# A bidirectional state-space scan on one core: the projection bank's timetable set one pair later from du on

## The chip, the cores and the metric

One core of one Trainium2 chip. The metric is the device time of one launch in microseconds (us); the shown number is the median of three timed runs. Engines: PE is the matrix engine (TensorE), DVE the vector engine, ACT the scalar (activation) engine, POOL the GpSimd engine, SP the engine whose queue issues the DMAs.

## The reference, cut to what matters

Two layers run one after the other. The first sends an image batch `x` (8, 64, 128, 128) through a Mamba block along the rows and through another along the columns, each forward and reversed in time. The second is a residual block of two 3x3 convolutions. The change touches the first alone:

```
xz = seq @ in_w.T;  x, z = split(xz)
x = silu(causal_conv(x))                       # u
B, C, dt = split(x @ xp_w.T)
delta = softplus(dt @ dt_w.T + dt_b);  A = -exp(A_log)
h[t] = exp(delta[t] * A) * h[t-1] + (delta[t] * x[t]) * B[t]     # 128 channels x 16 states
y[t] = sum_states(h[t] * C[t]) + x[t] * D
out = (y * silu(z)) @ out_w.T                  # forward and reversed, added
```

## The kernel before, in words

`scan_stage` does the state-space part. It cuts the work into 256 tiles of 8 sequences and each tile into two **units** (h = 0 and h = 1) of 4 sequences, so there are 512 units, handled in an unrolled loop of 12 units. Each unit holds 128 channels x 16 states, in 16 **pairs** (q = 0 to 15); a pair is a [128, 1024] image of which one half is the forward direction (FWD), the other the reversed one (REV).

Per unit and pair q the engines do this, each in its own order, held together by semaphores:

- POOL, `make_drive` (L781), writes `drive` = du x B for pair q+3 while DVE is at pair q. The ring of `drive` has four places, so POOL can't pass DVE by more.
- ACT, `make_decay` (L580, L584), writes `decay` = exp(delta x A) for pair q+2 into one of three PSUM places (`PLACE`), so it has to wait until the pair three before has given up its place: until DVE's read (L727) if DVE reads that pair, or only until DVE's scans if POOL does. In the first case a short copy (L580) zeroes some columns first, since DVE's scan wrote its states there.
- DVE runs two scans (L714), FWD and REV; between them it reads the pair before (L727, state x C) unless that pair is one of `BY_POOL` = (1, 4, 7, 10, 13), which POOL reads (L794). Pair 15 is shared (L791).
- PE sums four pairs' reads over the states into `y_bank` (`sum_row`, L445): the sums are listed at q = 4, 8, 12 and, for the last four pairs, at q = 0 of the next unit.

Beside this, the projections for the units to come go through a single PSUM bank, `p_bank`, one step after the other. `STEPS` lists them in order: kind, direction, which unit ahead, the pair at which PE fills the bank, and the pair at which ACT takes it. PE and ACT work through the steps as they come to that pair in their own order. The kinds: `ds` (PE adds the four parts of softplus, L422; ACT copies them to `e_one`, L542; then DVE's `make_du`, L693, reads the bank too), `bc` (B and C, L414, L539), `x` (causal convolution, L399, L530), `z` (L405; ACT runs the silu over `u`, L546, then over z, L629, with two loads of a function table), `dt` (L409, taken twice, `e_abs` L534 and `vpos` L535), `out` (output projection, L427, L640). A bank is filled when the step before has been taken; a `ds` bank is given back by DVE's `make_du`. `DU` says at which pair DVE does that. `SOFTPLUS` puts the four parts of softplus (L552, L558, L561, L565) behind ACT's steps at pairs 12 to 15. `GATE` (pair 4) and `UD` (pair 5) are DVE's gating (L736) and PE's addition of x D (L432).

The lines that hold the order:

```
# ACT, at each pair q
make_decay(U, h, cur, q + AHEAD)               # AHEAD = 2; first
for s, use, before, _ in rows:
    if s.act == q: take(s, ...)                # then the step of the bank
for at, part in SOFTPLUS:
    if at == q: softplus(U + 2, part, ...)     # then softplus
# PE, at each pair q
for s, _, before, _ in rows:
    if s.pe == q: fill(s, before, ...)
if q in GATHER: sum_row(U, GATHER.index(q))    # GATHER = (4, 8, 12)
# DVE, at each pair q, behind scan FWD, read of q - 1, scan REV and the gate
if s.kind == "ds" and DU[s.d] == q: make_du(1 - h, s.d, before + 1)
```

SP stores `du`, `delta` and B, C of the next unit to DRAM as they are made, and loads them back spread over the partitions (`du_rep`, `delta_rep`, `b_rep`, `c_rep`), in an order of its own with waits on the engines' counts. Behind `scan_stage` come group norm, the convolutions and the end (the last 2,475 us of the span).

Of the kernel before, what the change touches and what calls it, by code (L numbers as in the profile page):

```python
# [29 lines left out]
FWD, REV = 0, 1  # L30
# [61 lines left out]
class Step:  # L92
# [3 lines left out]
    def __init__(self, kind, d, of, pe, act):  # L96
# [2 lines left out]
        self.taken = 2 if kind == "ds" else 1  # L99


STEPS = [Step("ds", FWD, 1, 0, 2), Step("ds", REV, 1, 3, 5), Step("bc", 0, 1, 6, 6),
         Step("x", FWD, 2, 6, 7), Step("x", REV, 2, 7, 8), Step("z", 0, 1, 8, 9),
         Step("dt", FWD, 2, 9, 10), Step("dt", REV, 2, 10, 11), Step("out", 0, -1, 12, 13)]
SOFTPLUS = ((12, 0), (13, 1), (14, 2), (15, 3))
DU = {FWD: 2, REV: 5}
GATE, UD = 4, 5


# [5 lines left out]
FIRST_USES, FIRST_TAKEN = 12, 15  # L115
USES, TAKEN = len(STEPS), sum(s.taken for s in STEPS)


def plan(h, nxt):

    if nxt is not None:
        return STEPS
    return [s for s in STEPS if s.of < (2, 1)[h]]


def numbered(i, h, nxt):


    uses, taken = FIRST_USES + 2 * USES * i, FIRST_TAKEN + 2 * TAKEN * i
    rows = []  # L130
    for g in range(h + 1):
        rows = []
        for s in plan(g, nxt):
            rows.append((s, uses + 1, taken, taken + s.taken))
            uses, taken = uses + 1, taken + s.taken
    return rows


def scan_stage(nc, xs, rec, weights, consts, spill):

    with ExitStack() as ctx:
# [525 lines left out]
        def _(dve):  # L667
# [22 lines left out]
            def make_du(h, d, copied):  # L690

                dve.wait_ge(s_evac, copied)
                nc.vector.tensor_tensor(e_log[:, px(d)], p_bank[:, :], u[h][:, px(d)],  # L693
                                        ALU.mult).then_inc(s_evac, 1)
# [52 lines left out]
            def body(i, prev, cur, nxt):  # L747
                for U, h, w_prev, w_next, w_next2 in units(i, prev, cur, nxt):
                    for q in range(PAIRS):
# [10 lines left out]
                        for s, _, before, _ in numbered(i, h, nxt):  # L760
                            if s.kind == "ds" and DU[s.d] == q:
                                make_du(1 - h, s.d, before + 1)
# [632 lines left out]
```

## Time and profile before

| | |
|---|---|
| timed runs | median 28339.8 us (28336.45 to 28341.01) |
| profiled execution | 28328.42 us, its span 28326.5 us |
| busy share of the span | DVE 92%, POOL 90%, PE 64%, ACT 60% |
| 512 units of `scan_stage` | POOL's first and last read of a pair 15 start at 132.9 and 25850.8 us of the span |

The chain that ended last, as the page gives it, covers only the last microseconds, so the pace of the units is read from the lists of waits and the timelines. Times of a timeline are microseconds from the start of the span. Instructions of one engine follow each other closely and their records overlap by some hundredths, so distances are taken from start to start. In the groups below a unit of h = 0 begins at 10048.27 and one of h = 1 at 10098.62.

### The profile page before, as it was taken

How to read it: one execution, taken by the hardware profiler on the slowest of the kernel's cores; microseconds unless marked ns; L12 is line 12 of the kernel's file. 1: busy time of each engine (PE TensorE's matmuls, PEld its weight loads, DVE VectorE, ACT ScalarE, POOL GpSimd, SP SyncE). 2: the span in 40 equal slices, each digit the busy share in tenths (PEclk: the TensorE clock that was granted, in tenths of full speed). 3: DMA queues.
4: the chain of work that ended last, by engine and by line, in shares of the span. 5: the costliest groups of instructions: out<-in, count | busy, mean ns of one | idle time of the engine just before them, and what ended most of it. 6: DMA issues, size and time to landing. Idle time of an engine off the chain costs nothing. (4 is left out here: it accounts for less than half of the span.)

```text
span 28326.5 us, 285110 instructions
## 1 busy us (share of the span) xinstructions
PE 18128.9 (64%) x62778; PEld 5308.2 (19%) x62778; DVE 25923.5 (92%) x24083; ACT 16975.7 (60%) x23653; POOL 25540.9 (90%) x11268
## 2 busy tenths in 40 slices
PE   6666666666666666666666666666666666663383
PEld 1111111111111111111111111111111111110141
DVE  8999999999999999999999999999999999996211
ACT  5666666666666666666666666666666666663132
POOL 8999999999999999999999999999999999994000
PEclk8888888878888888888888888888888888886696
DMA  5555555555555555555555555555555555557757
GB/s 187 198 199 200 199 200 199 198 198 200 198 198 198 198 198 199 198 199 198 201 200 198 198 199 199 198 199 198 198 199 198 199 198 200 199 199 185 152 119 177
DMA packets 1896823, 5506.87 MB, mean 194 GB/s; under 512 B 346354, under 2 KB 610306, under 8 KB 1882258
## 3 DMA queue, kind: packets, MB, share of 16 engines
q1 hardware_dynamic: 1894792, 5485.39, 57.7%
q8 instruction: 592, 9.70, 0.1%
q14 instruction: 1439, 11.79, 0.1%
HBM read 4678.99 MB, written 805.60 MB: 194 GB/s over the span
## 5 line engine op out<-in xcount | busy, mean ns | idle before, releaser
L781 POOL TENSOR_TENSOR drive<-du_rep,b_rep 128x1024 f32<-128x1024 f32 x8192 | 19145.8, 2368 | 307.5 <-DVE state L714 176.8
L714 DVE TENSOR_TENSOR_SCAN decay<-decay,drive 128x512 f32<-128x512 f32 x10752 | 12622.8, 1212 | 128.7 <-POOL drive L781 53.1
L584 ACT ACTIVATE decay<-delta_rep,a_neg 128x1016 f32<-128x1016 f32 x8192 | 8993.6, 1106 | 591.0 <-DMA delta_rep<-delta_spread 451.0
L445 PE MATMUL y_bank<-read,sel_f 128*32 128x512 f32 x32768 | 5368.9, 786 | 2015.0 <-DVE gated L736 1800.5
L727 DVE TENSOR_TENSOR read<-decay,c_rep 128x1024 f32<-128x1024 f32 (+1 forms) x5632 | 6491.6, 1153 | 0.0
L714 DVE TENSOR_TENSOR_SCAN state<-decay,drive 128x512 f32<-128x512 f32 x5120 | 6162.9, 1204 | 0.2 <-ACT decay L584 0.2
L794 POOL TENSOR_TENSOR read<-state,c_rep 128x1024 f32<-128x1024 f32 x2560 | 6053.2, 2365 | 0.1
L580 ACT COPY decay<-zeros 128x8 f32<-128x8 f32 x5632 | 946.5, 168 | 6923.9 <-DVE read L727 6877.8
L422 PE MATMUL p_bank<-e_one,sel_f 128*128 128x512 f32 x2048 | 1601.7, 874 | 2818.9 <-ACT e_one L565 2641.0
L399 PE MATMUL p_bank<-xt,taps 128*128 128x512 f32 x4096 | 2090.2, 632 | 989.8 <-ACT u L530 514.0
L409 PE MATMUL p_bank<-u,to_dt 128*128 128x512 f32 x2048 | 1517.0, 831 | 1868.4 <-ACT vpos L535 1250.9
L445 PEld LDWEIGHTS y_bank<-read,sel_f 128*32 128x32 f32 x32768 | 1062.1, 130 | 5877.1 <-issue 5260.3
L422 PE MATMUL p_bank<-e_abs,sel_f 128*128 128x512 f32 x2048 | 1468.2, 810 | 0.0
L427 PE MATMUL p_bank<-gated,out_t 128*64 128x512 f32 x1026 | 996.6, 1074 | 692.6 <-ACT vpos L535 691.7
L432 PE MATMUL y_bank<-u,d_diag 128*128 128x512 f32 x2048 | 1263.0, 747 | 0.0
L422 PE MATMUL p_bank<-e_log,sel_f 128*128 128x512 f32 x2048 | 1245.4, 694 | 0.0
L399 PEld LDWEIGHTS p_bank<-xt,taps 128*128 128x128 f32 x4096 | 702.1, 191 | 2401.5 <-issue 962.4
L422 PEld LDWEIGHTS p_bank<-e_one,sel_f 128*128 128x128 f32 x2048 | 393.2, 240 | 3982.9 <-ACT e_one L565 3306.7
L530 ACT ACTIVATE u<-p_bank,cols 128x512 f32<-128x512 f32 x1024 | 696.1, 680 | 703.5 <-PE p_bank L399 703.4
L1175 PE MATMUL c_acc<-c_img,w_conv 64*64 64x512 f32 x9216 | 1006.6, 596 | 158.8 <-ACT c_img L1194 62.1
L422 PE MATMUL p_bank<-vpos,sel_f 128*128 128x512 f32 x2048 | 1086.6, 613 | 0.0
L1234 DVE BATCH_NORM_STATS2 c_stats<-c_out 128x512 f32 (+1 forms) x256 | 177.7, 694 | 939.8 <-ACT c_out L1207 939.8
(92 smaller groups left out, 14508.4 us busy)
## 6 DMA issues: line engine op xcount, KB each, us to landing
du_rep<-du_spread SPq DMA_DIRECT2D x2048, 512.0 KB, 6.2
delta_rep<-delta_spread SPq DMA_DIRECT2D x2048, 512.0 KB, 5.6
b_rep<-bc_spread SPq DMA_DIRECT2D x2048, 512.0 KB, 7.6
c_rep<-bc_spread SPq DMA_DIRECT2D x2048, 512.0 KB, 4.3
du_spread<-e_log SPq DMA_DIRECT2D x512, 512.0 KB, 2.7
delta_spread<-e_one SPq DMA_DIRECT2D x512, 512.0 KB, 3.6
xt<-in_xs SPq DMA_DIRECT2D x1024, 128.0 KB, 3.5
bc_spread<-bc SPq DMA_DIRECT2D x1024, 64.0 KB, 1.6
```

The costliest lines, as they stand in the source:

```text
L399: mm = nc.tensor.matmul(p_bank[:, :], taps[s][:, 2 * d + m, :], xt[:, :, offs[m]:offs[m] + SIDE], start=(m == 0), stop=(m == 1))
L409: nc.tensor.matmul(p_bank[:, :], to_dt[s][:, :], u[:, px(d)], start=True, stop=True).then_inc(s_proj, 1)
L422: mm = nc.tensor.matmul(p_bank[:, :], eye, part[:, px(d)], start=(n == 0), stop=(n == 3))
L427: nc.tensor.matmul(p_bank[0:CH, :], out_t[s][:, :], gated[:, :], start=True, stop=True).then_inc(s_proj, 1)
L432: mm = nc.tensor.matmul(y_bank[:, :], d_diag[s][:, :], u[h][:, px(d)], start=False, stop=False, skip_group_check=True)
L445: mm = nc.tensor.matmul(y_bank[32 * j:32 * j + 32, :], gather, read[:, (ROW * m + j) % READ_RING, px(d)], start=(m == 0 and d == FWD), sto ...
L584: nc.scalar.activation(inner(place[:, :]), inner(delta_rep[:, j, :]), ACT.Exp, scale=a_neg[s][:, ROW * j + m:ROW * j + m + 1]).then_inc(s_ ...
L714: nc.vector.tensor_tensor_scan(to[:, ::step], decay[PLACE[h][q]][:, px(d)][:, ::step], drive[:, q % DRIVE_RING, px(d)][:, ::step], 0.0, AL ...
L727: nc.vector.tensor_tensor(read[:, q % READ_RING, part], decay[PLACE[h][q]][:, part], c_rep[:, m, part], ALU.mult).then_inc(s_read_v, 1)
L781: nc.gpsimd.tensor_tensor(drive[:, q % DRIVE_RING, :], du_rep[h][:, j, :], b_rep[:, m, :], ALU.mult).then_inc(s_drive, 1)
L794: nc.gpsimd.tensor_tensor(read[:, q % READ_RING, :], state[:, (NG * h + pool_before(q)) % STATE_RING, :], c_rep[:, m, :], ALU.mult).then_i ...
L1175: mm = nc.tensor.matmul(acc[m % 4][h][64 * e:64 * e + 64, :], w[half, t, :], img[n][half, y:y + 4, dx:dx + SIDE], start=(t == 0), stop=(t ...
```

## The change

From `ds` REV on, every step is filled and taken one pair later, and DVE does both its `make_du` one pair later (3 and 6 for 2 and 5). `ds` FWD keeps its pairs (filled at 0, taken at 2). `SOFTPLUS`, `GATHER`, `GATE` and `UD` stay. In each engine's order this moves: on PE, the sum listed at q = 8 now stands ahead of z, and the sum listed at q = 12 ahead of out; on ACT, each take from `ds` REV on stands behind one more decay, `dt` REV shares pair 12 with the first part of softplus, and out shares pair 14 with the third.

```
-STEPS = [Step("ds", FWD, 1, 0, 2), Step("ds", REV, 1, 3, 5), Step("bc", 0, 1, 6, 6),
-         Step("x", FWD, 2, 6, 7), Step("x", REV, 2, 7, 8), Step("z", 0, 1, 8, 9),
-         Step("dt", FWD, 2, 9, 10), Step("dt", REV, 2, 10, 11), Step("out", 0, -1, 12, 13)]
+STEPS = [Step("ds", FWD, 1, 0, 2), Step("ds", REV, 1, 4, 6), Step("bc", 0, 1, 7, 7),
+         Step("x", FWD, 2, 7, 8), Step("x", REV, 2, 8, 9), Step("z", 0, 1, 9, 10),
+         Step("dt", FWD, 2, 10, 11), Step("dt", REV, 2, 11, 12), Step("out", 0, -1, 13, 14)]
 SOFTPLUS = ((12, 0), (13, 1), (14, 2), (15, 3))
-DU = {FWD: 2, REV: 5}
+DU = {FWD: 3, REV: 6}
```

## Rows read from the trace of the kernel before

**Rows 1.** The page's first part: busy us, share of the span, instructions.

```profile
PE 18128.9 (64%) x62778; PEld 5308.2 (19%) x62778; DVE 25923.5 (92%) x24083; ACT 16975.7 (60%) x23653; POOL 25540.9 (90%) x11268
```

**Rows 2.** Waits (total us, times, longest); POOL's reads of pair 15, first to last start.

```profile
DVE e_log L693 <- ACT e_one L542: 344.8, 237, 28.8
...
POOL drive L781 <- DVE state L714: 176.8, 250, 3.4
...
ACT e_abs L534 <- PE p_bank L409: 464.9, 540, 2.2
...
L791 POOL TENSOR_TENSOR read<-state_half,c_rep x512: 1252/1269/1392, 132.9 to 25850.8; 128x512 f32<-128x512 f32 x171
```

**Rows 3.** Windows, one unit of h = 1: length, busy of PE, PEld, DVE, ACT, POOL.

```profile
10098.62:10148.06 49.44, 33.43 (x104) 9.54 (x104) 49.44 (x47) 29.99 (x44) 49.44 (x23) 0.81 0.61 210
```

**Rows 4.** Timeline of DVE, unit from 10048.27: start, us, instruction [idle before, releaser].

```profile
10056.99 0.69 DVE L693 TENSOR_TENSOR e_log<-p_bank,u 128x512 f32<-128x512 f32 x1 [0.80 <-ACT e_one L542]
...
10068.88 1.21 DVE L727 TENSOR_TENSOR read<-decay,c_rep 128x1024 f32<-128x1024 f32 x1
10070.00 1.22 DVE L714 TENSOR_TENSOR_SCAN decay<-decay,drive 128x512 f32<-128x512 f32 x1
10071.13 1.20 DVE L714 TENSOR_TENSOR_SCAN state<-decay,drive 128x512 f32<-128x512 f32 x1
...
10081.20 1.20 DVE L727 TENSOR_TENSOR read<-decay,c_rep 128x1024 f32<-128x1024 f32 x1
...
10095.79 1.20 DVE L727 TENSOR_TENSOR read<-decay,c_rep 128x1024 f32<-128x1024 f32 x1
```

**Rows 5.** Timeline of ACT in the same unit.

```profile
10056.37 0.59 ACT L542 COPY e_one<-p_bank 128x512 f32<-128x512 f32 x1 [1.27 <-PE p_bank L422]
...
10063.43 2.14 ACT L584 ACTIVATE decay<-delta_rep,a_neg 128x1016 f32<-128x1016 f32 x2
10065.51 0.57 ACT L542 COPY e_one<-p_bank 128x512 f32<-128x512 f32 x1
10070.12 0.17 ACT L580 COPY decay<-zeros 128x8 f32<-128x8 f32 x1 [4.04 <-DVE read L727]
10070.23 1.11 ACT L584 ACTIVATE decay<-delta_rep,a_neg 128x1016 f32<-128x1016 f32 x1
...
10079.18 1.11 ACT L584 ACTIVATE decay<-delta_rep,a_neg 128x1016 f32<-128x1016 f32 x1
...
10084.55 1.11 ACT L584 ACTIVATE decay<-delta_rep,a_neg 128x1016 f32<-128x1016 f32 x1
...
10089.01 0.69 ACT L534 ACTIVATE e_abs<-p_bank,cols 128x512 f32<-128x512 f32 x1 [1.16 <-PE p_bank L409]
...
10090.16 0.18 ACT L580 COPY decay<-zeros 128x8 f32<-128x8 f32 x1
...
10091.30 1.05 ACT L552 ACTIVATE e_abs<-e_abs 128x1024 f32<-128x1024 f32 x1
...
10092.33 1.12 ACT L584 ACTIVATE decay<-delta_rep,a_neg 128x1016 f32<-128x1016 f32 x1
```

**Rows 6.** Timeline of PE: the two fills of dt.

```profile
10083.19 1.12 PE L409 MATMUL p_bank<-u,to_dt 128*128 128x512 f32 x2 [1.89 <-ACT zs L629]
...
10086.90 2.08 PE L409 MATMUL p_bank<-u,to_dt 128*128 128x512 f32 x2 [2.58 <-ACT vpos L535]
```

**Rows 7.** Windows over the dt REV fill in two units; PEclk is third from last.

```profile
10086.90:10088.98 2.08, 2.07 (x2) 0.49 (x2) 2.08 (x3) 0.94 (x1) 2.08 (x2) 0.50 0.96 333
...
10237.43:10238.55 1.12, 1.12 (x2) 0.29 (x2) 1.12 (x3) 0.95 (x1) 1.12 (x1) 1.00 1.02 406
```

**Rows 8.** Timeline of SP's queue: the loads of B for the next unit.

```profile
10076.42 1.40 SPq L310 DMA_DIRECT2D b_rep<-bc_spread  x2
```

**Rows 9.** The page's DMA issues: KB each, median us from issue to landing.

```profile
b_rep<-bc_spread SPq DMA_DIRECT2D x2048, 512.0 KB, 7.6
```

**Rows 10.** Timeline of POOL: drives of pair 15 and of the next unit's 0 and 1.

```profile
10088.53 7.01 POOL L781 TENSOR_TENSOR drive<-du_rep,b_rep 128x1024 f32<-128x1024 f32 x3
```

## The prediction

> **What bounds the kernel now.** I began with the page's first part [rows 1]: DVE and POOL are both busy for nine tenths of the span, PE and ACT for less than two thirds. So the pace is set by DVE or POOL, and by what they wait for. The list of waits [rows 2] says which of the two: POOL stands 176.8 us for DVE's scans, and DVE stands 344.8 us, in 237 waits, for ACT's `e_one`, which is the wait of `make_du`. The longest of these (28.8) I count to the start, ahead of the units; 316.0 us / 512 = 0.617 us per unit remain. The window over one unit of h = 1 [rows 3] shows DVE without idle time: 49.44 us. POOL's own work is 25540.9 / 512 = 49.88 us per unit [rows 1]. A unit takes 50.33 us now (POOL's reads of pair 15 run from 132.9 to 25850.8, 511 units apart [rows 2]). So DVE's own 49.44 lies just under POOL's 49.88, and with its waits it lies above; 50.33 - 49.44 - 0.617 = 0.27 us per unit are other waits, which I leave as they are. POOL then waits for DVE, and every further microsecond in which DVE stands still is paid in full. The timelines of one unit [rows 4, 5] give the durations for the sums below.
>
> **What the change removes.** `make_du` FWD moves from pair 2 to pair 3, while ACT still takes the bank at its pair 2. In the unit shown DVE waited 0.80 us for it, and went on 0.03 us after ACT's copy had ended (10056.37 + 0.59 = 10056.96; du at 10056.99) [rows 4, 5]. Pair 3 has two scans and a read, some 3.4 us by their starts (one 1.13, one 1.12, the read 1.12 [rows 4]), against 316.0 / 236 = 1.3 us for a mean wait. ACT's last part of softplus, which this bank waits for, comes up to about a microsecond later than now (out shares its pair with part 2), and still fits. I take the whole wait as gone: -0.617 us per unit.
>
> **What it adds, first place: `make_du` REV.** Before, ACT took this bank at its pair 5, behind the decay of pair 7. That decay's place came from pair 4, which POOL reads, so ACT needed no read of DVE, and `e_one` was ready long before DVE asked: it ended at 10065.51 + 0.57 = 10066.08 [rows 5], a microsecond before DVE came to it (some 10067.1: the read at 10068.88 less a scan of 1.13 and `make_du`'s own 0.6). After, ACT takes it at its pair 6, behind the decay of pair 8. That decay's place comes from pair 5, which DVE reads, and DVE does this read inside pair 6. The waiting row shows it: 4.04 us for DVE's read, ended by the read that began at 10068.88 [rows 4, 5]. So, per unit of either parity:
> - DVE, from the read's start: scan REV of pair 6 at 10070.00, free for `make_du` at 10071.13.
> - ACT: decay of pair 8 at 10070.23, end 10071.34; `e_one` behind two decays ended 10066.08 - (10063.43 + 2.14) = 0.51 after the last decay's end [rows 5], so here at 10071.85; 0.03 more until DVE goes on: 10071.88.
>
> DVE stands still for 10071.88 - 10071.13 = 0.75 us, where it had a microsecond in hand. ACT can't be earlier, since its decay hangs on DVE's own read just before. If PE were late it would be more, but its fill of this bank starts at the end of pair 3 and ACT comes at pair 6. I take +0.75 in every unit.
>
> **Second place: scan FWD of pair 15.** The dear step on ACT is z: silu over `u`, a table load ahead of it and one behind. It stands between two decays, and those two now start 5.37 us apart (10079.18, 10084.55 [rows 5]). Before, they were decays 11 and 12. After, they are decays 12 and 13, one pair nearer to the end of the unit, and `dt` REV comes to stand on top of softplus part 0 ahead of decay 15. I lay ACT's pieces in the new order from the start of decay 12, which itself hangs on DVE's read of pair 9 (start 10081.20; a decay starts 10070.23 - 10068.88 = 1.35 later, so 10082.55):
> - to decay 13: 5.37, less the zeroing copy that a place read by POOL doesn't need (10070.12 to 10070.23, 0.11): 5.26
> - to `e_abs` REV, with decay 13, the takes of `dt` FWD, decay 14 and PE's fill in between: 10089.01 - 10084.55 = 4.46
> - through both takes of `dt` REV, to softplus part 0: 10090.16 - 10089.01 = 1.15
> - to decay 15: 10092.33 - 10091.30 = 1.03, and its length 1.12
>
> Sum 13.02, and 0.03 until DVE goes on: 13.05 [all rows 5]. DVE wants decay 15 when it starts scan FWD of pair 15, which is one scan (1.13) before its read of pair 14 at 10095.79 [rows 4]: 10094.66, or 12.11 after decay 12's start. So DVE stands still for 0.94 us. By the same sum decay 13 is ready at 6.40 after the start of decay 12, where DVE needs it at about 6.5: just in time. Decay 14 also is in time.
>
> This second wait hangs on how long PE takes for `dt` REV. In the unit shown it is 2.08 us at a granted clock of 0.50 (1.2 GHz), in another unit 1.12 us at 1.00 (2.4 GHz) [rows 6, 7]. At 1.12 the `e_abs` REV comes 0.96 sooner, the sum is 12.09 instead of 13.05, and DVE doesn't wait at all. How often was it slow before? ACT's wait for this fill is 464.9 us in all [rows 2], 0.91 per unit, against 1.16 where the fill ran slowly [rows 5]: at most 0.78 of the units. After, PE has the sum of row 1 ahead of z, not behind it, so PE's last work before `dt` FWD ends earlier (by about 1.5 us, an estimate from ACT's order above), and its idle time there grows from 1.89 [rows 6] to over 3. In the unit shown an idle time of 1.89, 1.12 us of work and another 2.58 idle sufficed for the low clock [rows 6, 7]. I take the slow fill in all units: +0.94.
> The Trainium skill speaks to this too: "TensorE: Matmul & The Clock Gate", section "What's actually happening", says that the throttled state is the default and that activity releases it. Less activity ahead of the fill then means the low clock, which gives 28,890 us; the share of slow fills read from the rows of before (0.78) would give 28,783.
>
> **What else moves.** PE: bc, x, z, dt one pair later, still each ready by the time ACT has made the decay ahead of it, and the sums for rows 1 and 2 come at about the same time as now. SP: its queue waits for `make_du` REV and bc in order, so the stores of du and delta, the four loads of du and the first loads of B issue some 3 to 4 us later. B's second load is issued at 10076.42 + 1.40 = 10077.8, lands 7.6 later [rows 8, 9], at 10085.4, with the delay 10089.4; POOL wants the first at its drive of the next pair 0, at 10088.53 + 7.01 / 3 = 10090.9 [rows 10], and that drive itself moves back with DVE. So the transfers stay hidden, with 1.5 us in hand or more; if that cover went, each us late would stop POOL, which has some pairs' lead over DVE. POOL gets no work and no new wait that matters: it only waits longer for DVE.
>
> **Sum.** Per unit -0.617 + 0.75 + 0.94 = +1.073 us; DVE then needs 49.44 + 1.69 + 0.27 = 51.40 for a unit, well above POOL's 49.88. Times 512: +549 us. From the profiled execution's 28,328.4 us: 28,878. The median of the runs shown (28,339.8) is 11 us above that execution, so 28,890 as a timed median.
>
> **Rivals.**
> - The dt fill runs at the high clock, only `make_du` REV waits: -0.617 + 0.75 = +0.13 per unit, +68 us: 28,408. For it: the row at 1.12 us. Against it: three in four units were slow before, and PE idles more ahead of it now. Chance 0.1.
> - Faster: ACT has the REV bank copied by the time DVE asks, say because the decay of pair 8 isn't held by DVE's read. Then the FWD wait is gone and nothing takes its place until POOL's 49.88 bounds the unit. DVE would need 49.44 + 0.27 = 49.71, so POOL bounds, some 49.9 against 50.33 now: -0.43 per unit, -220 us: 28,120. It decides when the take ends 0.75 us sooner than in my sum. Against it: the 4.04 us wait that ends with the read [rows 5]. Chance 0.06.
> - Slower still: a third wait, most likely at decay 13, where my sum has about 0.1 us in hand. If PE's z, now behind a sum of reads that itself waits for POOL's read of pair 7, came 0.5 us late for ACT, both decay 13 and decay 15 would come 0.5 later, +0.4 and +0.5: +0.9 per unit, 29,350. Chance 0.12 for more than 29,000.
>
> **How the numbers follow.** The forecast (both waits) has 0.72, with its own range 28,770 (slow fills as often as before, 28,783) to 29,000. Between the unknown's ends the time runs from 28,408 to 28,890, and I keep the lower one in the range: 28,400 to 29,000 holds the forecast and the first rival. A change under 0.2% (57 us) can't be told from none here. Faster 0.06, same 0.05 (the lower half of the first rival), slower 0.89.
>
> **What would show it.** Right: DVE's waits for `e_one` in all 512 units at some 0.75, at the REV step; DVE waiting for ACT's `decay` some 0.9 per unit, ahead of pair 15, some 480 us in all against next to nothing; POOL's wait for DVE's scans growing to several hundred us; units of about 51.4 us; the `dt` REV fill at 2.1 us throughout. Wrong: no wait of DVE at pair 6, a dt fill of 1.1 us, or POOL waiting for `b_rep` or `du_rep`.

## The result, and the profile after

The changed kernel takes 29,091.35 us (median of four runs, 29,089.67 to 29,098.15) against 28,339.68 for the kernel before in the same session: a ratio of 1.0266, 95% interval 1.0248 to 1.0284. It is slower, as forecast, but by 752 us where I had 549, and it lies 91 us above the upper end of the range (29,000). The profiled execution has a span of 29,087.8 us, 761.3 more than before.

The page's first part (busy us, share, instructions) answers to [rows 1]:

```profile
PE 18428.2 (63%) x62778; PEld 5542.3 (19%) x62778; DVE 26033.1 (89%) x24083; ACT 16947.9 (58%) x23653; POOL 25546.4 (88%) x11268
```

The work is the same, instruction for instruction; DVE and POOL are busy for a smaller share of a longer span. The list of waits (total us, times, longest) answers to [rows 2]:

```profile
DVE decay L714 <- ACT decay L584: 620.3, 548, 23.7
DVE e_log L693 <- ACT e_one L542: 364.7, 513, 26.1
...
DVE state L714 <- ACT decay L584: 127.2, 103, 2.1
...
ACT u L530 <- PE p_bank L399: 2053.9, 1024, 6.0
...
ACT e_abs L534 <- PE p_bank L409: 548.8, 514, 2.2
...
POOL drive L781 <- DVE state L714: 893.3, 667, 4.9
POOL drive L781 <- DMA b_rep<-bc_spread: 74.9, 1, 74.9
```

In the kernel before, ACT's wait for the fills of x was:

```profile
ACT u L530 <- PE p_bank L399: 703.4, 643, 6.3
```

How to read it: DVE's scans of a pair that DVE itself reads write `decay`, those of a pair that POOL reads write `state`. Sorted by pair in the trace, the first row is pair 15 (510 waits, 506.9 us) and, 38 times, pair 0; the third is pair 13 (82 waits, 121.7 us) and, 21 times with some 0.26 us each, pair 1. `e_log` is `make_du`: 513 waits, two ahead of the units (26.1 and 4.4 us) and one in each of the 511 units that prepare another. POOL waits for DVE five times as long as before, and for B only once, at the start. ACT's waits for the loads of `delta` fell from 451.0 to 31.4 us. So the later transfers brought no wait that shows.

The timeline of DVE in one unit of h = 0 (from 10663.44) shows all three waits, at pair 6, at pair 13 and at pair 15:

```profile
10685.91 0.69 DVE L693 TENSOR_TENSOR e_log<-p_bank,u 128x512 f32<-128x512 f32 x1 [0.65 <-ACT e_one L542]
...
10696.60 1.20 DVE L727 TENSOR_TENSOR read<-decay,c_rep 128x1024 f32<-128x1024 f32 x1
...
10706.29 1.22 DVE L714 TENSOR_TENSOR_SCAN state<-decay,drive 128x512 f32<-128x512 f32 x1 [1.76 <-ACT decay L584]
...
10713.00 1.23 DVE L714 TENSOR_TENSOR_SCAN decay<-decay,drive 128x512 f32<-128x512 f32 x1 [1.01 <-ACT decay L584]
```

Instructions of DVE that follow without a wait overlap by some 0.09 us in the records (a scan lasts 1.22 and the next begins 1.13 later [rows 4]), and a wait also costs this overlap: 0.65 recorded is 0.74 lost, 1.01 is 1.10.

ACT in the same unit, at pair 6 and then from the takes of x on, answers to [rows 5]:

```profile
10684.15 0.17 ACT L580 COPY decay<-zeros 128x8 f32<-128x8 f32 x1 [3.95 <-DVE read L727]
10684.26 1.11 ACT L584 ACTIVATE decay<-delta_rep,a_neg 128x1016 f32<-128x1016 f32 x1
10685.30 0.58 ACT L542 COPY e_one<-p_bank 128x512 f32<-128x512 f32 x1
...
10699.10 0.69 ACT L530 ACTIVATE u<-p_bank,cols 128x512 f32<-128x512 f32 x1 [2.77 <-PE p_bank L399]
10699.69 0.17 ACT L580 COPY decay<-zeros 128x8 f32<-128x8 f32 x1
10699.78 1.11 ACT L584 ACTIVATE decay<-delta_rep,a_neg 128x1016 f32<-128x1016 f32 x1
...
10705.06 1.11 ACT L584 ACTIVATE decay<-delta_rep,a_neg 128x1016 f32<-128x1016 f32 x1
...
10709.52 0.69 ACT L534 ACTIVATE e_abs<-p_bank,cols 128x512 f32<-128x512 f32 x1 [1.06 <-PE p_bank L409]
10710.10 0.68 ACT L535 ACTIVATE vpos<-p_bank,cols 128x512 f32<-128x512 f32 x1
10710.82 1.06 ACT L552 ACTIVATE e_abs<-e_abs 128x1024 f32<-128x1024 f32 x1
...
10711.87 1.10 ACT L584 ACTIVATE decay<-delta_rep,a_neg 128x1016 f32<-128x1016 f32 x1
```

At pair 6 the decay waits for DVE's read, and `e_one` ends at 10685.88, 0.03 before `make_du`. Further on, decay 12 (10699.78) stands behind the take of x REV, which waited 2.77 us for PE. DVE had read pair 9 at 10696.60, so decay 12 could have begun at 10697.95 and came 1.83 late. Decay 13 (10705.06) and DVE's scan of pair 13 are late by as much.

PE's timeline shows why x came late; first this unit, then the next (h = 1), where there was no wait at pair 13:

```profile
10681.64 1.98 PE L432 MATMUL y_bank<-u,d_diag 128*128 128x512 f32 x4
10686.66 1.92 PE L414 MATMUL p_bank<-u,xp_t 128*32 128x512 f32 x4 [3.03 <-DVE e_log L693]
10690.73 3.77 PE L399 MATMUL p_bank<-xt,taps 128*128 128x512 f32 x4 [2.15 <-ACT bc L539]
10695.28 3.78 PE L399 MATMUL p_bank<-xt,taps 128*128 128x512 f32 x4 [0.78 <-ACT u L530]
...
10703.80 1.12 PE L409 MATMUL p_bank<-u,to_dt 128*128 128x512 f32 x2 [1.34 <-ACT zs L629]
...
10743.82 3.78 PE L399 MATMUL p_bank<-xt,taps 128*128 128x512 f32 x4 [2.95 <-ACT bc L539]
10748.38 1.99 PE L399 MATMUL p_bank<-xt,taps 128*128 128x512 f32 x4 [0.78 <-ACT u L530]
```

And the windows over three of these fills of x, with the granted clock third from last:

```profile
10690.73:10694.50 3.77, 3.77 (x4) 1.17 (x4) 3.77 (x5) 0.88 (x1) 3.77 (x2) 0.50 0.59 175
10695.28:10699.06 3.78, 3.78 (x8) 1.24 (x12) 3.78 (x5) 1.05 (x2) 3.78 (x2) 0.50 0.98 347
10748.38:10750.37 1.99, 1.99 (x8) 0.75 (x12) 1.99 (x3) 1.04 (x2) 1.99 (x2) 1.00 0.84 257
```

A fill of x takes 1.99 us at 1.00 (2.4 GHz) and 3.78 at 0.50 (1.2 GHz). In the kernel before, a fill of x FWD ran at 1.00:

```profile
10072.18:10074.17 1.99, 1.99 (x4) 0.67 (x4) 1.99 (x3) 0.69 (x2) 1.99 (x2) 1.00 0.31 80
```

After, PE idles 3.03 us for `make_du` REV and 2.15 to 2.95 us for ACT's take of bc, with the one fill of bc between them, before it comes to x; the fill of x FWD is then slow in both units shown, and x REV in one of them. Over the whole run PE's idle time for the take of bc grew from 474.4 us (511 times) to 1,429.1 (511), and the one for `make_du` REV ahead of bc from 1.4 us to 1,298.2 (512). Of the 510 units whose fills of x can be followed in the trace, the fill of x FWD ran at 1.00 in 489 before and in none after (the mean granted clock of the fill is 0.8 or less in every one, 0.5 in most), and the fill of x REV was at 0.50 in 21 before and in 82 after. DVE waited for ACT ahead of pair 13 in exactly these 82 units. ACT's wait for the fills of x grew from 703.4 us to 2,053.9.

### The profile page after: what moved, and what is told of

Same layout as the page of the kernel before. It is cut to its first block and busy times, and to the rows that moved or that the text cites. A ratio compares the mean times of both kernels' runs of the same rounds, so it can differ in the third digit from the quotient of the medians.

```text
span 29087.8 us, 285110 instructions
## 1 busy us (share of the span) xinstructions
PE 18428.2 (63%) x62778; PEld 5542.3 (19%) x62778; DVE 26033.1 (89%) x24083; ACT 16947.9 (58%) x23653; POOL 25546.4 (88%) x11268
## 5 line engine op out<-in xcount | busy, mean ns | idle before, releaser
L714 DVE TENSOR_TENSOR_SCAN decay<-decay,drive 128x512 f32<-128x512 f32 x10752 | 12551.0, 1211 | 630.5 <-ACT decay L584 620.3
L714 DVE TENSOR_TENSOR_SCAN state<-decay,drive 128x512 f32<-128x512 f32 x5120 | 6202.2, 1211 | 132.7 <-ACT decay L584 127.2
L445 PE MATMUL y_bank<-read,sel_f 128*32 128x512 f32 x32768 | 4768.0, 707 | 163.0 <-DVE gated L736 125.0
L399 PE MATMUL p_bank<-xt,taps 128*128 128x512 f32 x4096 | 3019.3, 878 | 1829.0 <-ACT bc L539 1429.1
L422 PE MATMUL p_bank<-e_one,sel_f 128*128 128x512 f32 x2048 | 1678.8, 913 | 3792.5 <-ACT e_one L565 2777.7
L409 PE MATMUL p_bank<-u,to_dt 128*128 128x512 f32 x2048 | 1697.6, 923 | 2162.7 <-ACT vpos L535 1211.2
L530 ACT ACTIVATE u<-p_bank,cols 128x512 f32<-128x512 f32 x1024 | 704.8, 688 | 2053.9 <-PE p_bank L399 2053.9
L399 PEld LDWEIGHTS p_bank<-xt,taps 128*128 128x128 f32 x4096 | 975.6, 264 | 3943.4 <-issue 1795.9
L445 PEld LDWEIGHTS y_bank<-read,sel_f 128*32 128x32 f32 x32768 | 976.2, 122 | 3794.7 <-issue 3766.5
L422 PE MATMUL p_bank<-e_abs,sel_f 128*128 128x512 f32 x2048 | 1609.9, 882 | 0.0
L414 PE MATMUL p_bank<-u,xp_t 128*32 128x512 f32 x2048 | 632.7, 700 | 1298.2 <-DVE e_log L693 1298.2
L422 PE MATMUL p_bank<-e_log,sel_f 128*128 128x512 f32 x2048 | 1430.2, 790 | 0.0
L693 DVE TENSOR_TENSOR e_log<-p_bank,u 128x512 f32<-128x512 f32 x1024 | 698.5, 682 | 364.7 <-ACT e_one L542 364.7
```

Source lines behind the costliest of these rows:

```text
L399: mm = nc.tensor.matmul(p_bank[:, :], taps[s][:, 2 * d + m, :], xt[:, :, offs[m]:offs[m] + SIDE], start=(m == 0), stop=(m == 1))
L409: nc.tensor.matmul(p_bank[:, :], to_dt[s][:, :], u[:, px(d)], start=True, stop=True).then_inc(s_proj, 1)
L422: mm = nc.tensor.matmul(p_bank[:, :], eye, part[:, px(d)], start=(n == 0), stop=(n == 3))
L445: mm = nc.tensor.matmul(y_bank[32 * j:32 * j + 32, :], gather, read[:, (ROW * m + j) % READ_RING, px(d)], start=(m == 0 and d == FWD), sto ...
L530: nc.scalar.activation(u[h][:, px(d)], p_bank[:, :], ACT.Identity, bias=cols[s][:, 0:1]).then_inc(s_evac, 1)
L714: nc.vector.tensor_tensor_scan(to[:, ::step], decay[PLACE[h][q]][:, px(d)][:, ::step], drive[:, q % DRIVE_RING, px(d)][:, ::step], 0.0, AL ...
```

## The experiments

Theory A: three waits on ACT's order add up, two from where a take or a part of softplus stands, one from x fills at PE's low clock. Theory B, the rival: PE's low clock alone does it and ACT's order is harmless. Late transfers were a third suspect; the single wait of POOL for B above already speaks against it. The kernel before took 28,329.9 us beside e1 to e4 and 28,333.7 beside e5 to e8, against 28,339.7 beside the changed kernel, so a difference between one of these runs and the changed kernel is uncertain by some 10 us; ratios are to the kernel before beside the run.

**e1, the take of ds REV one pair earlier.**

```
-Step("ds", REV, 1, 4, 6)
+Step("ds", REV, 1, 4, 5)
```

> The changed kernel, with ACT's take of ds REV back at its pair 5 (the fill at 4, make_du REV at 6 and all later steps as changed). Theory A, the order on ACT: make_du REV waits 0.745 us per unit because ACT's take stands behind the decay of pair 8, which stands behind DVE's own read of pair 5; behind the decay of pair 7 it ends at the latest some 4 us before DVE asks. The wait at pair 6 goes, 0.745 x 512 = 381 us: 29,091 - 381 = 28,710 us (28,640 to 28,760, as the later two waits may move a little). Theory B, the rival: TensorE's low clock in the fills of ds REV, x and dt is what costs, and ACT's order is harmless: nothing here makes PE faster, so 29,090 within 60.

Measured 28,908.68 us, 1.0203 of the kernel before (1.0186 to 1.0220): 183 us faster than the changed kernel, half of what A said. Its list of waits:

```profile
DVE decay L714 <- ACT decay L584: 611.4, 544, 23.7
...
DVE state L714 <- ACT decay L584: 308.6, 247, 2.1
DVE e_log L693 <- ACT e_one L542: 32.7, 2, 28.3
```

The wait at pair 6 is gone wholly (the two waits left are ahead of the units), so its cause is shown: the take's place on ACT. It was 332 us recorded, with 511 x 0.09 of overlap 378. But the row of pair 13 grew from 127.2 to 308.6 us, in 144 more units, and took 181 + 144 x 0.09 = 194 us back: 378 - 194 = 184, against 183.6 between the two spans.

**e2, softplus part 0 one pair later.**

```
-SOFTPLUS = ((12, 0), (13, 1), (14, 2), (15, 3))
+SOFTPLUS = ((13, 0), (13, 1), (14, 2), (15, 3))
```

> The changed kernel, with part 0 of softplus one pair later (pair 13, behind decay 15, ahead of part 1); nothing else. Theory A: scan FWD of pair 15 waits 1.09 us per unit since part 0 (1.06 us) stands ahead of decay 15 on ACT. Behind it, decay 15 ends about 12.10 us after decay 12's start, where DVE wants it at 12.13: the wait goes almost wholly, some 1.05 x 512 = 540 us: 28,550 us (28,480 to 28,640). The table loads and the fills of dt stay as slow as they are. Theory B: the slow fill of dt REV alone makes the wait; it is unchanged, so the decay is as late as before for all but the part's own time, and the part moved behind delays the last part of softplus and with it the next unit's first decays by the same 1.06: 29,050 to 29,100.

Measured 28,895.67 us, 1.0200 (1.0182 to 1.0217): 196 us faster, a third of the forecast.

```profile
DVE state L714 <- ACT decay L584: 453.9, 286, 2.1
DVE e_log L693 <- ACT e_one L542: 363.2, 513, 26.2
...
DVE decay L714 <- ACT decay L584: 72.7, 37, 23.6
```

Pair 15's wait is gone, though the dt fill stayed slow (ACT's wait for it is 548.7 us, as in the changed kernel); so B fails here too. Again pair 13 took back much: 326.7 us more. (620.3 - 72.7) + 511 x 0.09 = 594 given, 327 + 183 x 0.09 = 343 taken, 251 in sum; measured were 203 between the spans, and the last 48 I didn't follow.

**e3, `make_du` FWD alone, in the kernel before.**

```
-DU = {FWD: 2, REV: 5}
+DU = {FWD: 3, REV: 5}
```

> The kernel before, with make_du FWD alone moved from pair 2 to pair 3; every fill and take stays as in the kernel before. Theory A: the FWD wait (0.617 us per unit, 316 us) goes and nothing comes in its place, until POOL with 49.88 us per unit is the bound: 28,120 us (28,080 to 28,200). Rival: the wait only moves, since make_du FWD a pair later makes the fill of ds REV late for ACT's pair 5 and so make_du REV waits: 28,340 or above.

Measured 28,165.24 us, 0.9941 (0.9925 to 0.9958), within A's range. The FWD wait is gone, though not wholly for nothing in its place: `make_du` REV now waits in 70 units (60.9 us), as the rival had it, and DVE waits some 82 us for decays 12 and 13. A unit takes 50.01 us (POOL's reads of pair 15 run from 132.7 to 25688.0), close to POOL's own 49.88. The one part of the change that removes a wait is worth 165 us when done alone.

**e4, PE kept at work around the fill of dt FWD.** A zeroed [128, 32] tile `none_t` is added; its products change no sum. The added lines, cut, with the counts written in:

```
+def add_nothing(h, times):
+    for n in range(times):
+        nc.tensor.matmul(y_bank[32 * (n % 4):32 * (n % 4) + 32, :], none_t[:, :], u[1 - h][:, px(FWD)],
+                         start=False, stop=False, tile_position=(0, 32 * (n % 4)), ...)
...
 project_dt(u[h], s.d, w_next2)
+if s.d == FWD: add_nothing(h, 2)
...
 project_z(xt[1 - h], w_next)
+add_nothing(h, 1)
```

> The changed kernel, with products of zero weights added into y_bank on PE in its idle time: one behind the fill of z and two behind the fill of dt FWD (512 columns each; the sums stay as they are), so that PE is at work ahead of the fill of dt REV. If the low clock of that fill is a term of the wait at pair 15, as in my sum: the fill takes 1.12 us at a granted clock of 1.00 instead of 2.07 at 0.50, all of ACT's work behind it comes 0.95 sooner, the wait falls from 1.09 to about 0.15 us per unit: 29,091 - 0.94 x 512 = 28,610 us (28,550 to 28,750). If the wait comes from ACT's own work alone, or the fill stays slow: 29,090, or more by the time that the added products delay a fill.

Measured 28,918.07 us, 1.0206 (1.0189 to 1.0223): 173 us faster than the changed kernel, not 480.

```profile
DVE state L728 <- ACT decay L597: 390.0, 251, 2.1
DVE e_log L707 <- ACT e_one L555: 365.4, 513, 28.3
...
DVE decay L728 <- ACT decay L597: 88.6, 34, 22.7
...
ACT e_abs L547 <- PE p_bank L412: 6.6, 12, 2.2
```

ACT's wait for the fill of dt fell from 548.8 us to 6.6 and the one at pair 15 went (1.5 us in 9 units are left; the rest of the `decay` row is pair 0): the slow fill is one term of that wait, as the prediction had it, and part 0's place is another; either one's removal suffices. Pair 13 took 262.8 us back.

So three removals gave the same picture, and the sums above had all left pair 13 as it was. The next four test it.

**e5, PE kept at work ahead of the fills of x.** The same products, eight behind the addition of x D and eight behind the fill of bc, none elsewhere.

> The changed kernel, with products of zero weights added into y_bank on PE: eight behind the addition of x D and eight behind the fill of bc (the sums stay as they are), so that PE is at work ahead of the two fills of x. Theory A (three waits; the third stands ahead of scan FWD of pair 13 in just those units in which both fills of x run at the low clock): both fills take 2.0 us at a granted clock of 1.00 in nearly all units, the waits at pair 13 (some 0.25 us per unit over both parities, most in units of h = 0) go, those at pairs 6 and 15 stay: 29,091 - 130 = 28,960 us (28,930 to 29,010). If the fills of x have nothing to do with pair 13: 29,090, or above it by what the added products delay a fill.

Measured 28,982.35 us, 1.0229 (1.0212 to 1.0246): 109 us below the changed kernel, 122 between the spans.

```profile
DVE decay L727 <- ACT decay L596: 592.5, 536, 23.0
ACT u L542 <- PE p_bank L402: 585.5, 514, 6.3
...
DVE state L727 <- ACT decay L596: 5.5, 21, 0.3
```

The wait at pair 13 is gone (the 21 waits left are at pair 1), and DVE's waits at pairs 6 and 15 are as they were. Both fills of x ran at 1.00 in all 510 units followed, and PE's idle time for the take of bc fell from 1,429.1 us to 619.5. Nothing was changed here but what PE did before the fills of x, so the low clock of these fills is shown to be the cause of this wait.

**e6, all three taken away** (e1, e2 and e5 together).

> The changed kernel with all three taken away: ACT's take of ds REV at its pair 5, softplus part 0 at pair 13, and the added products ahead of the fills of x. Theory A: no wait is left at pairs 3, 6, 13 and 15, DVE needs 49.44 us and POOL 49.88 per unit, so POOL bounds: 28,150 us (28,090 to 28,250), faster than the kernel before by some 0.6%. If some part of the loss has another cause (late transfers, the sums of reads moved on PE): that part stays, 28,350 or more.

Measured 28,142.94 us, 0.9933 (0.9917 to 0.9950), within the forecast and faster than both kernels.

```profile
DVE state L727 <- ACT decay L596: 106.9, 126, 1.5
...
DVE decay L727 <- ACT decay L596: 71.0, 33, 23.7
DVE e_log L706 <- ACT e_one L554: 30.5, 2, 26.1
...
ACT zs L641 <- PE p_bank L408: 99.6, 105, 1.8
...
PE y_bank L455 <- POOL read L807: 858.6, 495, 9.2
```

With the three waits gone the whole loss is gone, and 191 us of gain are left. What remains in the first row has another cause: 21 of the 126 waits are at pair 1, and the 105 at pair 13 (101.4 us) stand in the very 105 units in which ACT waited for the fill of z. That fill now stands behind a sum of reads which waits for POOL's read, as the prediction's rival of a third wait had it; here the fills of x ran at 1.00 throughout. It costs little in this run: a unit takes 49.94 us (POOL's reads of pair 15 run from 130.4 to 25650.6), close to POOL's own 49.88. The later transfers cost nothing that can be seen.

**e7, e1 and e2 together, without the products.**

> The changed kernel with ACT's take of ds REV at its pair 5 and softplus part 0 at pair 13, without added products. Theory A: the waits at pairs 6 and 15 go (0.745 and 1.09 per unit), and the waits at pair 13 stay or grow, as they did when either of the two was taken away alone (to 0.6 to 0.9 per unit, where half the units had both fills of x slow): 28,300 to 28,600 us, all of what stands above 28,150 at pair 13. If the waits at pair 13 were a consequence of those at pairs 6 or 15: none is left, 28,150.

Measured 28,703.35 us, 1.0131 (1.0114 to 1.0148), above the forecast's upper end by 100.

```profile
ACT u L530 <- PE p_bank L399: 2646.5, 1021, 6.3
DVE state L714 <- ACT decay L584: 660.2, 406, 2.1
```

Pair 13 alone now holds DVE up for 655 us in 385 units (the other 21 waits of the row are at pair 1): it is no consequence of the other two. Between e6 and e7 lie 567 us by the spans and 553 us in this row.

**e8, the later steps alone.** The kernel before with bc to out one pair later, and ds REV and `DU` as they were.

> The kernel before, with the steps from bc to out one pair later as in the change, but ds REV and both make_du where they were (fill 3, take 5, du 2 and 5). Theory A: the wait for make_du FWD stays (0.617 per unit), none comes at make_du REV, and the wait at pair 15 comes (1.09 per unit, 558 us), with the one at pair 13 in those units where PE, idle longer behind the fill of bc, has both fills of x at the low clock (0 to 0.8 per unit, up to 410): 28,890 to 29,300 us. Rival: the loss came with ds REV and make_du alone: 28,340.

Measured 29,388.15 us, 1.0371 (1.0353 to 1.0388), 88 above the forecast's end and slower than the whole change.

```profile
DVE decay L714 <- ACT decay L584: 609.8, 545, 23.6
...
DVE e_log L693 <- ACT e_one L542: 459.6, 406, 26.2
...
DVE state L714 <- ACT decay L584: 329.7, 284, 2.1
```

So the loss at pairs 13 and 15 comes with the later steps. The wait for `make_du` FWD stayed and even grew (344.8 before [rows 2]), which the move of `DU` avoids in the change.

The traces can be counted for the same thing everywhere. The fill of x REV ran at the low clock in 82 units of the changed kernel, 226 of e1, 266 of e2, 233 of e4, none of e5, 386 of e7 and 263 of e8; DVE waited for ACT ahead of pair 13 in 82, 226, 265, 233, none, 385 and 263 units, and these are the same units (but for one each in e2 and e7, where the trace puts the wait down to POOL's read).

## Why the prediction was wrong

The direction and the two waits that it named were right, and so was what each waits for; the sum was 212 us too small (761 by the profiles, 549 forecast). One term was left out (the fills of x, some 136 us) and one was too small (77 us). The first alone takes the time past the range's upper end, the second alone would not.

- Credit, `make_du` FWD (-0.617 per unit, -316): right. After, DVE waits for `e_one` 513 times, two ahead of the units and 511 at the REV step; none is left at the FWD step. e3 shows what the move is worth alone, up to POOL's bound.
- First place, `make_du` REV (+0.75, +384): right to a hundredth (0.65 recorded and 0.09 of overlap make 0.74), in every unit but the last. e1 shows the cause.
- Second place, pair 15 (+0.94, +481): right in place and cause (e2, e4), but 1.10 in size, +77 us in all. The mis-sized term is "through both takes of `dt` REV, to softplus part 0", 1.15: it is 10710.82 - 10709.52 = 1.30. In the kernel before, decay 14 stood between the takes and part 0. Now part 0 directly follows the take whose result it waits for, and starts 0.04 after that has ended (10710.10 + 0.68 = 10710.78), where ACT's instructions otherwise overlap by a tenth. The dt REV fill was slow throughout (510 of 510 units), as forecast, but the way to it was not: PE's idle time ahead of dt FWD was to grow to over 3 us, and it is 1.34 in the unit shown and 946.7 / 510 = 1.86 in the mean (610.7 / 512 = 1.19 before). The slow fill in all units is in part luck; why it was slow in all and not in two thirds of them, as before, no run shows.
- The failed step: "still each ready by the time ACT has made the decay ahead of it", under what else moves. It holds for bc and z (the wait for dt REV stood in the sum), and not for x. I followed TensorE's clock to the fill of dt and didn't ask what PE did before the fills of x, where its idle time grew from 0.83 us (a take of bc that came at once) to 3.03 and at least 2.15. Where the fill of x REV was slow too, decay 12 came late and with it decay 13: the row's 127.2 us recorded and 103 x 0.09, some 136 us. I had a third wait at decay 13 as a rival with a chance of 0.12, by z and not by x, and only as an excess over 29,000.
- The sum with what was measured: -316 + 381 + 558 + 136 = 759, against 761. That it comes so close is partly luck: the three waits added carry their overlap and the credit doesn't (235 x 0.09 = 21 us), and 4.4 us of the credit are a second wait ahead of the units, which is still there. With both it is -333 + 381 + 558 + 136 = 742, and 19 us stay unplaced.

The page cited in the prediction ("TensorE: Matmul & The Clock Gate", section "What's actually happening", of the Trainium skill: the throttled state is the default, activity releases it) bears on the fills of x just as on those of dt. For x the rows agree: 0.50 behind the longer idle times, 1.00 in e5, where PE had work ahead of them and ACT's wait for x fell from 2,053.9 to 585.5 us. For dt e4 agrees (ACT's wait for the fill fell to 6.6 us); the idle times of the changed kernel alone don't show it.

Open: what decides in which units the fill of x REV is slow too. In the changed kernel 78 of the 82 are units of h = 0, in e1 most are units of h = 1, and their number differs from run to run as counted above. The experiments show what such a fill costs, not what decides it in a single unit. More such units are what took back, in e1, e2 and e4, half to two thirds of the wait that each took away; that the shorter unit is the reason is a guess that no run tests.

## What to carry to other kernels

When steps of a software pipeline move by one slot, look up for each of them what its engine is behind at the new slot: the same instruction can be free behind one neighbour (a decay whose place POOL gives back) and cost a stall behind the next (one whose place the waiting engine gives back itself). Then go through every fill on TensorE that moves and add up the idle time ahead of it, since a fill at the low clock took nearly twice as long here (3.78 us for 1.99) and made the next engine late. And try the parts of such a change alone: here one line of it (`make_du` FWD a pair later) made the kernel 0.6% faster, and the rest of it cost more than five times as much.

## What the runs showed of the hardware that I had not expected

Adding products of zeros on PE, and so more work, made the kernel faster: 16 per unit took 122 us off the span (e5), three per unit 170 us (e4). And one wait's removal brought another's growth: in e2, 594 us were given and 343 taken back, with the fill of x REV at the low clock in 266 units where it had been in 82. What links the two was not tested.
